# Delta-rule attention: values copied from PSUM by ScalarE, keys transposed and squared one step earlier

**Profile.** The page is one execution under the profiler, slowest core; times in us unless marked ns, Lnnn a source line. Parts: engine busy times, 40 slices in busy tenths (PEclk is TensorE's granted clock), DMA queues, the critical chain, the costliest instruction groups (busy, mean ns, idle before and its releaser), DMA issues. The chain is left out here.

```text
span 2959.5 us, 51086 instructions
## 1 busy us (share of the span) xinstructions
PE 2636.6 (89%) x18554; PEld 1838.1 (62%) x18554; DVE 1916.1 (65%) x3898; ACT 1377.4 (47%) x2581; POOL 1642.4 (55%) x3457
## 2 busy tenths in 40 slices
PE   5797863699999999999999999999999999998697
PEld 2554542467667766767767767767767676676343
DVE  5474531577777777777777777777777777774233
ACT  4342421355554555555555555555545555543222
POOL 0481430666666666666666666666666666664101
PEclk9798885799999999999999999999999999999799
DMA  1000001011111111121111111111111111110000
GB/s 52 1 1 30 1 14 39 27 58 49 40 47 40 47 40 51 37 60 53 47 61 40 47 40 47 41 51 37 54 52 54 62 40 47 40 48 8 30 8 21
DMA packets 99464, 115.74 MB, mean 39 GB/s; under 512 B 75024, under 2 KB 77968, under 8 KB 90768
## 3 DMA queue, kind: packets, MB, share of 16 engines
q1 hardware_dynamic: 99216, 112.49, 12.1%
HBM read 101.20 MB, written 2.88 MB: 35 GB/s over the span
## 5 line engine op out<-in xcount | busy, mean ns | idle before, releaser
L1415 PE MATMUL psum<-x,d_w 128*128 128x512 f32 x1024 | 501.6, 614 | 52.6 <-DVE d_cv L1823 25.0
L1368 POOL TENSOR_TENSOR d_inv<-d_inv,d_prod 128x126 f32<-128x126 f32 (+22 forms) x992 | 365.9, 369 | 77.7
L1364 POOL TENSOR_TENSOR d_prod<-d_inv,d_blk 128x126 f32<-128x126 f32 (+22 forms) x992 | 351.0, 354 | 77.5 <-DVE d_blk L1921 2.3
L1680 ACT ACTIVATE d_Und<-psum,d_sc 128x128 f32<-128x128 f32 x448 | 140.2, 364 | 479.1 <-PE psum L1465 479.0
L1415 PEld LDWEIGHTS psum<-x,d_w 128*128 128x128 f32 x1024 | 187.6, 196 | 209.1 <-issue 153.5
L1424 PE MATMUL psum<-d_wz,x 128*128 128x256 f32 x1024 | 272.4, 389 | 3.4 <-DVE d_V L1852 0.2
L1823 DVE SCALAR_TENSOR_TENSOR d_cv<-psum,d_taps,d_cv 128x1023 f32<-128x1023 f32 (+2 forms) x192 | 243.5, 1268 | 20.3 <-ACT d_cv L1694 19.1
L1867 DVE SCALAR_TENSOR_TENSOR d_rest<-psum,d_mine,d_V 128x128 f32<-128x128 f32 x448 | 135.9, 345 | 175.0 <-PE psum L1524 174.8
L1455 PE MATMUL psum<-d_yq,d_wo 128*128 128x512 f32 x520 | 244.6, 604 | 0.8 <-ACT d_yq L1666 0.8
L1879 DVE SCALAR_TENSOR_TENSOR d_S<-d_S,d_mine,psum 128x128 f32<-128x128 f32 x384 | 115.7, 344 | 177.9 <-PE psum L1479 177.9
L1672 ACT ACTIVATE d_z<-psum 128x256 f32<-128x256 f32 x256 | 98.4, 384 | 269.6 <-PE psum L1424 269.6
(11 more groups left out here) (301 smaller groups left out, 6038.9 us busy)
## 6 DMA issues: line engine op xcount, KB each, us to landing
d_G<-rows SPq DMA_DIRECT2D x32, 1024.0 KB, 5.1
d_qe<-rows SPq DMA_DIRECT2D x32, 1024.0 KB, 4.6
d_w<-in_w_heads SPq DMA_DIRECT2D x17, 512.0 KB, 3.3
d_inv<-seed SPq DMA_DIRECT2D x32, 256.0 KB, 2.6
d_TT<-d_TTc SPq DMA_DIRECT2D x128, 64.0 KB, 2.3
d_wz<-in_w_gates SPq DMA_DIRECT2D x16, 256.0 KB, 3.0
d_wo<-in_w_out SPq DMA_DIRECT2D x16, 256.0 KB, 2.6
x<-in_x SPq DMA_DIRECT2D x1, 2048.0 KB, 7.8
```

What stands on the lines that cost most here:

```text
L1364: pool.tensor_tensor(prod, T[:, 0:m, j:j + 1].to_broadcast([P, m, w]), mid(A[:, j, j + 1:], m), ALU.mult).then_inc(solve_step, 1)
L1368: pool.tensor_tensor(T[:, 0:m, j + 1:], T[:, 0:m, j + 1:], prod, ALU.add).then_inc(solve_step, 1)
L1415: mm = pe.matmul(wide[:, j * W:(j + 1) * W], t.w[:, kt, w * P:(w + 1) * P], x[:, kt, b * L + j * W:b * L + (j + 1) * W], start=kt == 0, st ...
L1680: ins = act.activation(t.Und[:, c % 2, r * P:(r + 1) * P], banks[3][:, r * P:(r + 1) * P], ACT.Copy, scale=sc(b)[:, 2, c, r:r + 1])
```

**Timings so far.**

| | before |
|---|---|
| median of 3 runs | 2956.75 us (2954.98 to 2958.12) |
| the profiled execution | 2961.55 us, span 2959.5 us |
| TensorE matmul busy | 2636.6 us, 89% |
| VectorE busy | 1916.1 us, 65% |
| ScalarE busy | 1377.4 us, 47% |
| GpSimd busy | 1642.4 us, 55% |
| granted TensorE clock, mean | 0.955 |

**Reference program.**

```python
mixed = hidden @ W_qkv                                  # q, k, v
mixed = silu(conv4(mixed)); q, k, v = split(mixed)      # 16, 16, 32 heads of 128
q = q * rsqrt(sum(q * q) + eps);  k = k * rsqrt(sum(k * k) + eps)
beta = sigmoid(b); g = -exp(A_log) * softplus(a + dt_bias)
attn = inverse(I + lower(beta * k @ k.T * decay))       # per chunk
for j in chunks:                                        # the scan over a state of 128 x 128
    v_new = attn @ (beta * v)[j] - attn @ (beta * exp(g) * k)[j] @ state
    out = exp(g) * q[j] @ state + lower(q[j] @ k[j].T * decay) @ v_new
    state = state * exp(g_last) + (k[j] * decay_to_end).T @ v_new
out = rmsnorm(out * silu(z)) * norm_w @ W_out
```

**Change tried.**

`move_v` goes from VectorE to ScalarE: in chunks 1 and 2 one pair of values is copied ahead of the news of the chunk and one behind it. The keys are transposed from `t.ck`, in the step of their convolution, instead of one step later from `t.key`; `t.K` has three buffers for that instead of two. The squares are taken from the transposed copy, 128 columns at a time with an accumulated sum (`square_k`), and `nk` with its eight matmuls goes. The reciprocal of the sums moves behind `rms` on VectorE. Constants that nothing reads are left out.

```diff
-                 + only(scan, "z5") + only(follow, "kt0") + only(conv, "nk") + only(follow, "kt1") + only(scan, "z6")
+                 + only(scan, "z5") + only(conv, "kt0", "kt1") + only(scan, "z6")
...
# TensorE
-                    pe.matmul(pair(banks[2]), K(b)[:, c, :], t.Und[:, c % 2, :], start=True, stop=True).then_inc(state_add, 1)
+                    pe.matmul(pair(banks[2]), t.K[:, (it.n + 1) % 3, c, :], t.Und[:, c % 2, :], start=True, stop=True).then_inc(state_add, 1)
...
-                    if conv and c == 5:
-                        out = take("nk")
-                        pe.wait_ge(key_squared, z["key_squared"] + 1)
-                        norm(out, t.yq[:, :]).then_inc(spare_ready, 1)
...
-                    if follow and c == 5:
-                        turn("kt1", [cut(key(o), 4 + j) for j in range(4)])
+                    if conv and c == 5:
+                        turn("kt1", [cut(t.ck, 4 + j) for j in range(4)])
...
-                    if follow and c == 4:
-                        turn("kt0", [cut(key(o), j) for j in range(4)])
+                    if conv and c == 4:
+                        pe.wait_ge(key_done, z["key_done"] + 1)
+                        turn("kt0", [cut(t.ck, j) for j in range(4)])
...
# ScalarE
+                def move_v(m):
+
+                    act.wait_ge(spare_ready, at[f"vt{m}"] + 1)
+                    for i in range(2):
+                        c = 2 * m + i
+                        ins = act.activation(V(o)[:, c, :], spare(f"vt{m}")[:, i * R * P:(i + 1) * R * P], ACT.Copy,
+                                             scale=t.root[:, c:c + 1])
+                    ins.then_inc(given(f"vt{m}"), 1)
...
+                def square_k(i):
+
+                    moved(act, f"kt{i}")
+                    for j in range(4):
+                        ins = act.activation(t.yq[:, (4 * i + j) * P:(4 * i + j + 1) * P], t.K[:, it.n % 3, 4 * i + j, :], ACT.Square,
+                                             accum_out=t.kss[:, 4 * i + j:4 * i + j + 1])
+                    ins.then_inc(key_squared, 1)
...
+                    if follow and c in (1, 2):
+                        move_v(2 * c - 2)
                     if scan:
                         scale_news(c)
+                    if follow and c in (1, 2):
+                        move_v(2 * c - 1)
...
                     if conv and c == 4:
-                        if past:
-                            act.wait_ge(spare_ready, at["po1"] + 1)
-                        if follow:
-                            act.wait_ge(spare_ready, at["nq"] + 1)
-                        act.wait_ge(key_done, z["key_done"] + 1)
-                        act.activation(t.yq[:, :], t.ck[:, :], ACT.Square).then_inc(key_squared, 1)
                         begin(2)
...
-                    if follow and c == 5:
+                    if conv and c == 5:
                         move_k(1)
+                        square_k(1)
                     if scan and c == 5:
                         act.wait_ge(gated, z["gated"] + 4)
...
                         square_y(first, 0)
                     if scan and c < NC - 1:
                         gate(c + 1)
-                    if follow and c == 4:
+                    if conv and c == 4:
                         move_k(0)
...
+                        square_k(0)
# VectorE
-                    if follow and c == 1:
-                        since(dve, roots, z["roots"])
-                        move_v(0)
                     if follow and c == 2:
-                        move_v(2)
...
-                    if follow and c in (1, 2):
-                        move_v(1 if c == 1 else 3)
```

More of the change, by code:

```diff
@@ L79, in last, with constants @@
     return ap.unsqueeze(2).to_broadcast([p, w, n])
-def constants(nc, k, banks):
-    with stage(nc, "zeroed", "selected", "blocks_drawn", "below_ready", "below_copied") as (
-            block, zeroed, selected, blocks_drawn, below_ready, below_copied):
+def constants(nc, k):
+    with stage(nc, "zeroed") as (block, zeroed):
         @block.gpsimd
@@ L87, in _ @@
             pool.memset(k.ident[:, :], 0.0)
-            pool.memset(k.identb[:, :], 0.0)
             pool.memset(k.ones[:, :], 1.0)
@@ L92, in _ @@
             pool.memset(k.after[:, :], 1.0)
[L93 to L97, removed]
+            pool.memset(k.eps5[:, :], 1e-5).then_inc(zeroed, 1)
             pool.wait_ge(zeroed, 1)
             sel = pool.affine_select
-            for m in (k.ident, k.identb):
-                sel(out=m[:, :], in_=m[:, :], compare_op=ALU.not_equal, fill=1.0, base=0,
-                    pattern=[[-1, P]], channel_multiplier=1)
+            sel(out=k.ident[:, :], in_=k.ident[:, :], compare_op=ALU.not_equal, fill=1.0, base=0,
+                pattern=[[-1, P]], channel_multiplier=1)
             sel(out=k.upto[:, :], in_=k.upto[:, :], compare_op=ALU.is_ge, fill=0.0, base=0,
@@ L108, in _ @@
                 pattern=[[-1, P]], channel_multiplier=1)
[L110 to L131, removed]
 def layernorm(nc, k, banks, r, x, part):
@@ L1168 @@
     "keys_seen", "rest_ready", "news", "decayed", "news_moved", "state_add", "state_ready", "outs", "gated",
-    "key_done", "key_copied", "key_squared", "ik_ready", "silu_done", "q_squared", "scales", "grams", "PT_ready",
+    "key_done", "key_copied", "key_squared", "key_summed", "ik_ready", "silu_done", "q_squared", "scales", "grams", "PT_ready",
     "mine_ready", "taps_ready", "ngc_ready", "rows_in", "decay_in", "qe_ready", "masked", "G_ready",
@@ L1184, in __init__ @@
     def __init__(self, before, b, h, scan=False, follow=False, conv=False, past=False, load_wo=False, load_w=False):
+        self.n = before.n + 1 if before else 0
         self.before, self.b, self.h, self.o = before, b, h, 1 - b
@@ L1209, in __init__ @@
         if conv:
-            here.update(key_done=1, key_squared=1, ik_ready=1, roots=1, taps_ready=1, ngc_ready=1, rows_in=16, masked=2, G_ready=2, product=4, started=4,
+            here.update(key_done=1, key_squared=2, key_summed=1, ik_ready=1, roots=1, taps_ready=1, ngc_ready=1, rows_in=16, masked=2, G_ready=2, product=4, started=4,
                         chained=8, tapped=4)
@@ L1227, in steps @@
     wide = k.psum[:, 0:2, :].rearrange("p j l -> p (j l)")
-    key, qe, V, K, PT, TT, mine, sc = ((lambda m: (lambda p: m[:, p]))(m) for m in (
-        t.key, t.qe, t.V, t.K, t.PT, t.TT, t.mine, t.sc))
+    key, qe, V, PT, TT, mine, sc = ((lambda m: (lambda p: m[:, p]))(m) for m in (
+        t.key, t.qe, t.V, t.PT, t.TT, t.mine, t.sc))
     col = lambda m, p, f, c, r: m[:, p, f, c, r:r + 1]
@@ L1241, in steps @@
             keys_seen, rest_ready, news, decayed, news_moved, state_add, state_ready, outs, gated,
-            key_done, key_copied, key_squared, ik_ready, silu_done, q_squared, scales, grams, PT_ready,
+            key_done, key_copied, key_squared, key_summed, ik_ready, silu_done, q_squared, scales, grams, PT_ready,
             mine_ready, taps_ready, ngc_ready, rows_in, decay_in, qe_ready, masked, G_ready,
@@ L1683, in scale_news @@
                     act.activation(t.Un[:, c % 2, :], pair(banks[3]), ACT.Copy).then_inc(news_moved, 1)
+                def move_v(m):
[5 more added lines that the diff above has]
+                    ins.then_inc(given(f"vt{m}"), 1)
                 def move_k(i):
                     act.wait_ge(spare_ready, at[f"kt{i}"] + 1)
-                    act.activation(K(o)[:, 4 * i:4 * i + 4, :].rearrange("p c a -> p (c a)"), spare(f"kt{i}")[:, :],
+                    act.activation(t.K[:, it.n % 3, 4 * i:4 * i + 4, :].rearrange("p c a -> p (c a)"), spare(f"kt{i}")[:, :],
                                    ACT.Copy).then_inc(given(f"kt{i}"), 1)
+                def square_k(i):
[4 more added lines that the diff above has]
+                    ins.then_inc(key_squared, 1)
                 def begin(s):
@@ L1726, in _ @@
                         move_yT("pyt0", 0)
+                    if follow and c == 1:
+                        since(act, rest_ready, z["rest_ready"])
+                        since(act, roots, z["roots"])
+                    if follow and c in (1, 2):
+                        move_v(2 * c - 2)
                     if scan:
                         scale_news(c)
+                    if follow and c in (1, 2):
+                        move_v(2 * c - 1)
                     if past and c == 3:
@@ L1755, in _ @@
                         if conv:
-                            act.wait_ge(spare_ready, at["nk"] + 1)
+                            act.wait_ge(key_squared, z["key_squared"] + 2)
+                        if follow:
+                            act.wait_ge(spare_ready, at["nq"] + 1)
                         square_y(first, 0)
@@ L1759, in _ @@
                         gate(c + 1)
-                    if follow and c == 4:
+                    if conv and c == 4:
                         move_k(0)
+                        if past:
```

(16 more changed lines are left out.)

**Estimate beforehand.** TensorE was taken to bound the kernel in the long stage of heads. Net 0.9 + 1.3 - 1.2 = 1.0 us in some 30 steps, about 30 us, gave 2926 us, range 2895 to 2952.

**After the run.** The kernel now needs 1.6% less time.

| | before | after |
|---|---|---|
| median | 2955.86 us, 4 runs (2954.84 to 2958.12) | 2909.85 us, 4 runs (2902.04 to 2916.39) |
| ratio | | 0.9842, 95% interval 0.9817 to 0.9868 |
| the profiled execution | 2961.55 us, span 2959.5 us | 2916.39 us, span 2914.4 us |
| TensorE matmul busy | 2636.6 us | 2590.9 us |
| VectorE busy | 1916.1 us | 1819.6 us |

The kernel is 46 us faster (1.6%).

The account below looks back on a forecast made before the run.

Parts of the forecast that it names:

- the values leave VectorE: Turn of values: TensorE's 1.45 us wait for VectorE's late move mostly goes with ScalarE copying; 1.3 us won a step.
- the pair that it copies ahead of its other work of the chunk: The first pair of values, moved ahead of the news, fits into ScalarE's wait for that news.
- The column sums off TensorE: Chunk 5: eight column sums, 1.84 us, leave TensorE's queue; the inverse's operand limits the gain to at most 0.9 us.
- the step that failed: ScalarE near chunk 5: eight squares of about 0.39 us each replace one of 1.07 us; 1.2 us given back.
- GpSimd's solve has slack enough: Chunk 5: the solve was done by 1458.3 and its result used only at 1459.96.
- The other four: Four squares on ScalarE come ahead of the squares of y, chunk 6's gate and two copies for the solve's next product.

**Why the prediction was right, and which of its steps were not.**

It forecast 2926 us, between 2895 and 2952, and faster; the kernel takes 2909.85 us instead of 2955.86 us. The direction, the range and the main cause hold. One step named the wrong engine, and two terms were too small. The stage of heads repeats one step some 30 times; by its steps the gain is 1.6 us each, where 1.0 us was forecast. The missing 0.6 us come to 18 us in 30 steps, near the 16 us by which the time came out below the forecast.

**The main cause: the values leave VectorE.** The forecast was 1.3 us a step, because TensorE waited 1.45 us for VectorE to copy a pair of transposed values, behind a tap (one product of the convolution) and a state update. With the copies moved to ScalarE alone the kernel took 2908.14 us, as little as the whole change, with steps of 66.5 us instead of 68.05 us: 1.55 us a step. The term was a little too small. ScalarE's two copies take 0.83 us, and the pair that it copies ahead of its other work of the chunk costs nothing, as forecast. VectorE's copy, 0.88 us, had started only behind a tap of 1.28 us and a state update of 0.61 us. The Trainium skill ("PSUM — Partial Sum Buffer", section "Engine vs sequencer instructions") says that the queues of ScalarE, VectorE and GpSimd are strict FIFO. The traces agree: the wait, 21.8 us in 15 steps before, was gone when the same copies stood in another engine's queue.

**The column sums off TensorE.** The forecast was at most 0.9 us a step out of 1.84 us of matmuls, since the operand of the next product, that with the inverse in chunk 5, is not ready earlier. That product now waits 0.79 us for its operand, as the forecast had it. With the keys' part alone (and the unused constants out) steps fell by 1.2 us, to 66.85 us, and the time to 2915.5 us. So this term was too small too. What it left out, 0.3 to 0.4 us, is VectorE's: it no longer waits 1.1 us for the column sums, and TensorE no longer waits 0.4 us for a tap behind that.

**What gives part back: the step that failed.** The forecast was 1.2 us a step lost to ScalarE, whose eight squares with sums come ahead of the news (`v_new`) and of the copies for the solve, while "GpSimd's solve has slack enough". The engine is wrong, and the slack was not enough. The loss is 1.15 us (66.45 us a step, where 65.3 us are reached without it); that this is so near the 1.2 us is luck, as the 1.2 us were worked out for another engine from squares of 0.39 us. In the whole change ScalarE's squares cost nothing: four take 1.2 us, 0.3 us each, and end as the news of chunk 5 arrives. The other four do make ScalarE's copies for the solve late, as forecast: these start 1.15 us behind the end of the matmuls that they read (1370.34 for 1369.19), where it was 0.04 us before. But they are still done 1.35 us ahead of TensorE's next product of the solve. With the keys' part alone TensorE stands 0.13 us a step there. The solve had 1.7 us of slack before (done at 1458.26, used at 1459.96), and it ends no earlier in a step after. Moving the values brings VectorE 1.55 us nearer to that end, and having no column sums to wait for 1.4 us (free at 1458.58, not at 1459.96). So VectorE stands 1.3 us a step for GpSimd, its last tap comes late, and TensorE waits 0.88 us ahead of chunk 6. With the first 4 of the solve's 31 rounds left out the kernel took 2867.9 us, and with all work kept and one tap of VectorE put ahead of the solve's result 2872.0 us. The same shortening with the values alone left the step at 66.5 us, and with the keys' part alone VectorE never waits for the solve and 0.4 us of its slack are left: the solve binds only when both parts are in.

**So the two halves do not add.** Alone they bring 1.55 and 1.2 us a step, together 1.6 us; with the tap put ahead they add up to the step that was measured (68.05 - 1.55 - 1.2 = 65.3 us).

**The start, which the forecast left out.** Without the unused constants the load of the input is issued at 3.01 instead of 7.31 us, and TensorE's first matmul starts at 20.70 instead of 25.29 us. Leaving them out alone measured 2953.97 us, ratio 0.9992 (0.9982 to 1.0001), so it is small. The first step of the changed kernel began 8 us earlier, 5.2 us in the kernel with the constants alone left out. The kernel with the values alone and the same kernel with the shortened solve differ by 4.5 us in the same place, which that edit does not touch, so how much of the 8 us is due to the change is open.

**The granted clock, which had not been expected, and two durations.**

In the profiled execution of the whole change five steps (the one that ends at 801.9 and four from 1400.0 to 1672.5) last 68.0 to 68.2 us instead of 66.45 us, and their mean granted clock is 0.97 and not 1.00. The last step (2536.6 to 2604.4) is a sixth: 67.8 us at 0.97, where the last step of the kernel with the values alone takes 66.2 us at 1.00. The same six microseconds of a good and of such a step (windows of one timeline: range, us, busy us of TensorE, its weight load, VectorE, ScalarE, GpSimd, granted clock, DMA share, GB/s):

```profile
1369.60:1372.60 3.00, 2.12 (x6) 0.76 (x5) 2.90 (x6) 1.87 (x4) 0.81 (x1) 1.00 0.80 175
1372.60:1375.60 3.00, 3.00 (x107) 2.43 (x107) 2.04 (x7) 0.83 (x3) 2.06 (x9) 1.00 0.61 246
1436.00:1439.00 3.00, 2.12 (x4) 0.99 (x5) 2.90 (x6) 1.91 (x4) 0.88 (x1) 0.75 0.76 153
1439.00:1442.00 3.00, 3.00 (x92) 1.29 (x93) 0.72 (x4) 0.00 (x0) 2.06 (x9) 0.68 0.66 268
```

In both steps TensorE stands 0.88 us for the tap, in the first slice. In the second step the clock then falls from 2.4 to 1.2 GHz for about 3.4 us in all (means of 0.75 and 0.68 over 3 us each) and the step is 1.7 us longer. In each of the six steps it falls at this place and nowhere else. Six steps at 1.6 us are about 10 us, an estimate, and this execution is the slowest of the four with the lowest mean clock; the other three have a mean clock of 0.955, 0.956 and 0.959 and take 2910.96, 2908.73 and 2902.04 us. Whether the clock fell in their steps too is not known, as only their means are on record. In the profiled executions of the kernels without the 0.88 us wait (the kernel before, the constants alone left out, the values alone, the keys alone, both kernels with the shorter solve, the tap first) no step inside the stage is longer than its neighbours by over 0.2 us. So in these traces the falls are seen only with the 0.88 us wait, which comes soon behind the small 32x32 matmuls of the solve; one trace of each kernel does not show more. Length alone does not explain them: the kernel before stood 1.45 us between chunks 1 and 2 of each step and its clock stayed at 1.00, and in most steps after the same wait brings no fall. What decides is open.

For the copy of values out of PSUM the traces show no difference between the engines: 128x256 with a factor took 478 ns on VectorE before and 476 ns on ScalarE after. So the move cost nothing but a place in a queue. The page of the Trainium skill "Trainium Architecture — The Big Picture" (section "The five engines, in one table") advises against simple arithmetic on ScalarE: per element VectorE is up to about 3 times as fast. Of that factor this copy shows nothing, and the measured times decide.

A square of 128x128 with a sum is two instructions on ScalarE, 297 ns and a read of the accumulator of 187 ns, that overlap: in a row of four, one pair starts about 0.3 us after the other. The estimate of 0.39 us was taken from exponentials of 128x128 that carry a bias (388 ns).

**What to carry to other kernels.**

When a wait is put down to an engine, see what stands in its queue ahead of the instruction waited for; here an engine that was idle there and takes as long for the copy removed the wait whole. Before adding up gains in a software pipeline, set each against the slack of every chain that the change does not shorten: here 1.7 us of GpSimd's slack was less than the 2.9 us by which VectorE moved forward, and 42 us of 88 were lost. Then look for work that the waiting engine could do first: one tap moved by a few lines gave 38 us back.
